# Attention in a transformer block: where value products, the norm and the fillers stand in a head's order

### What is the reference?

```python
mod = (_silu(L0_c) @ L0_wmod).reshape(L0_c.shape[0], 6, 1, -1)
sa, ca, ga, sb, cb, gb = (mod[:, 0], mod[:, 1], mod[:, 2], mod[:, 3], mod[:, 4], mod[:, 5])
ga = (2 * (ga >= 0) - 1) * jnp.maximum(jnp.abs(ga), 0.25)
gb = (2 * (gb >= 0) - 1) * jnp.maximum(jnp.abs(gb), 0.25)
h = _layernorm(x, axis=-1) * (1 + ca) + sa
x = x + ga * _L0_attn_ref(h, ...)      # layer norm, q/k/v, softmax(q k^T / 8) v, Wo
h = _layernorm(x, axis=-1) * (1 + cb) + sb
x = x + gb * _L0_ffn_ref(h, ...)       # ternary weights, x rounded to 8 bits
```

### Which lines change?

- The value products are issued later: two of a head (steps 6 and 7) now come behind the scores issued at `b` = 0 of the next head, none at `b` = 1, three each at `b` = 2 and 3. Before it was one at `b` = 0 and 1 and three at `b` = 2 and 3. The wait for VectorE's maximum moves with the first product from `b` = 1 to `b` = 2.
- The fillers: three at `b` = 0 and two at `b` = 1, then the norm, then three. Before: five, the norm, three.
- `pr` has seven places for six; the squares have one place for two. Other buffers move to make room.
- A gate takes three operations of VectorE for five.

```diff
-    pr = sb("pr", [128, 6, 1024], BF16, 160)
+    pr = sb("pr", [128, 7, 1024], BF16, 160)
...
-    sq = sb("sq", [128, 2, 512], BF16, 184)
+    sq = sb("sq", [128, 512], BF16, 206.5)
+    sqp = sb("sqp", [128, 2, 512], BF16, 184)
...
-                if s >= 6:
-                    a.wait_ge(s_pv, s - 5)
-                a.activation(pr[:, s % 6, :], bank2(2 * (s % 3)), AF.Exp,
+                if s >= 7:
+                    a.wait_ge(s_pv, s - 6)
+                a.activation(pr[:, s % 7, :], bank2(2 * (s % 3)), AF.Exp,
...
             def gate(dst, t1, t2, src):
 
-                v.tensor_scalar(t1, src, 0.25, None, ALU.max)
-                v.tensor_scalar(t2, src, -1.0, 0.25, ALU.mult, ALU.max)
+                v.tensor_scalar(t1, src, 0.0, 0.5, ALU.is_ge, ALU.subtract)
                 v.drain()
-                v.scalar_tensor_tensor(t1, src, 0.0, t1, ALU.is_ge, ALU.mult)
-                v.scalar_tensor_tensor(t2, src, 0.0, t2, ALU.is_lt, ALU.mult)
+                v.scalar_tensor_tensor(t2, src, 4.0, t1, ALU.mult, ALU.mult)
                 v.drain()
-                return v.tensor_tensor(dst, t1, t2, ALU.subtract)
+                return v.scalar_tensor_tensor(dst, t2, 0.5, t1, ALU.max, ALU.mult)
...
-                    v.tensor_tensor(sq[:, h % 2, :], st, st, ALU.mult).then_inc(s_sqr, 1)
+                    v.tensor_tensor(sq[:, :], st, st, ALU.mult).then_inc(s_sqr, 1)
...
-                                   pr[:, s % 6, c], start=(j == 0 and h == 0),
+                                   pr[:, s % 7, c], start=(j == 0 and h == 0),
...
-                    t.matmul(PS[:, 6, :], onesb[:, :], sq[:, u % 2, :],
+                    t.matmul(PS[:, 6, :], onesb[:, :], sq[:, :],
...
                     else:
+                        pv(8 * h - 2)
                         pv(8 * h - 1)
-                    fill(h, range(0, 5))
+                    fill(h, range(0, 3))
                 elif b == 1:
+                    fill(h, range(3, 5))
                     norm(h - 1)
                     fill(h, range(5, 8))
+                elif b == 2:
                     if h >= 1:
                         t.wait_ge(s_o, h)
                         if unit(h - 1) is not None:
                             t.wait_ge(s_nm, norms_before(h - 1) + 1)
-                    pv(8 * h)
+                    for s in range(8 * h, 8 * h + 3):
+                        pv(s)
                 else:
-                    if b == 3:
-                        spread(h)
-                    for s in range(8 * h + 3 * b - 5, 8 * h + 3 * b - 2):
+                    spread(h)
+                    for s in range(8 * h + 3, 8 * h + 6):
                         pv(s)
             t.wait_ge(s_exp, NS)
+            pv(NS - 2)
             pv(NS - 1)
```

More of the change, by code:

```diff
@@ L69, in build_nc @@
     macc0 = sb("macc0", [128, D], F32, 156)
-    pr = sb("pr", [128, 6, 1024], BF16, 160)
+    pr = sb("pr", [128, 7, 1024], BF16, 160)
     acc = sb("acc", [128, 2 * D], F32, 160)
-    ot = sb("ot", [128, 2, 512], F32, 172)
-    rt = sb("rt", [128, 2, 512], F32, 176)
+    ot = sb("ot", [128, 2, 512], F32, 174)
+    rt = sb("rt", [128, 2, 512], F32, 178)
     ca1 = sb("ca1", [128, D], F32, 168)
@@ L76, in build_nc @@
     yr = sb("yr", [128, 3, D], BF16, 176)
-    macc1 = sb("macc1", [128, D], F32, 180)
-    enc = sb("enc", [128, D], I32, 180)
-    sq = sb("sq", [128, 2, 512], BF16, 184)
+    macc1 = sb("macc1", [128, D], F32, 182)
+    enc = sb("enc", [128, D], I32, 182)
+    sq = sb("sq", [128, 512], BF16, 206.5)
+    sqp = sb("sqp", [128, 2, 512], BF16, 184)
     gt2 = sb("gt2", [128, 512], F32, 190)
@@ L136, in build_nc @@
     rsc = small("rsc", [128, NT], F32)
-    assert cur[0] <= 207 * KB, cur[0] / KB
+    assert cur[0] <= 206.5 * KB, cur[0] / KB
     PS = nc.psum_tensor("PS", [128, 8, 512], F32).__enter__()
@@ L540, in _ @@
                     v.wait_ge(s_kqe, n + 1)
-                    v.tensor_tensor(sq[:, 0, :], k_st[:, 0, c], k_st[:, 0, c], ALU.mult
+                    v.tensor_tensor(sqp[:, 0, :], k_st[:, 0, c], k_st[:, 0, c], ALU.mult
                                     ).then_inc(s_sqr, 1)
@@ L546, in _ @@
                         v.wait_ge(s_kqe, n + 2)
-                        v.tensor_tensor(sq[:, 1, :], q_st[:, 0, c], q_st[:, 0, c], ALU.mult
+                        v.tensor_tensor(sqp[:, 1, :], q_st[:, 0, c], q_st[:, 0, c], ALU.mult
                                         ).then_inc(s_sqr, 1)
@@ L774, in _ @@
                     t.wait_ge(s_sqr, (0, 2, 4, 5)[b] + j + 1)
-                    t.matmul(PS[:, 6 + j, :], onesb[:, :], sq[:, j, :], start=True, stop=True
+                    t.matmul(PS[:, 6 + j, :], onesb[:, :], sqp[:, j, :], start=True, stop=True
                              ).then_inc(s_np, 1)
```

### What did one profiled run look like?

The page is one execution under the profiler, slowest core; times in us unless marked ns, Lnnn a source line. Parts: engine busy times, 40 slices in busy tenths (PEclk is TensorE's granted clock), DMA queues, the critical chain, the costliest instruction groups (busy, mean ns, idle before and its releaser), DMA issues.

```text
span 900.4 us, 12087 instructions; the slowest of 8 cores (895.4 to 900.4 us)
## 1 busy us (share of the span) xinstructions
PE 720.2 (80%) x3365; PEld 247.6 (27%) x3432; DVE 615.5 (68%) x921; ACT 668.2 (74%) x815; POOL 86.6 (10%) x86
## 2 busy tenths in 40 slices
PE   0204669999899979988998999999998877879876
PEld 0101224322222223322222222222222222324332
DVE  3699772255667687777776676777656576688885
ACT  0056454699999987997998999999999994554452
POOL 1210000010010010001011000000000100233331
PEclk9956789999999999999999999999999999889998
DMA  8998352130051233224117212121100331355434
GB/s 221 308 165 209 78 71 45 33 81 8 16 99 62 83 68 68 61 81 80 55 42 173 76 40 36 30 48 36 24 12 13 130 116 65 94 152 164 144 102 163
DMA packets 84096, 79.96 MB, mean 89 GB/s; under 512 B 63168, under 2 KB 71360, under 8 KB 83008
## 3 DMA queue, kind: packets, MB, share of 16 engines
q1 hardware_dynamic: 59024, 50.35, 20.6%
q0 software_dynamic: 25008, 28.85, 14.9%
HBM read 60.31 MB, written 8.39 MB: 76 GB/s over the span
## 4 chain that ended last, share of the span: by engine, by line
PE 55%; DVE 20%; issue 10%; ACT 6%; DMA 4%; DVEq 2%; SPq 1%; another core or an unknown queue 1%; ACTq 0%
PE PS L809 24%; PE PS L799 14%; PE PS L827 6%; PE PS L751 5%; DMA wst<-wmod 3%; ACT pr L409 2%; DVE hr L728 2%; DVE hr L731 2%; DVE nq L627 2%; DVE x L698 2%; DVE nk L627 2%; PE PS L837 2%; ACT jkb L424 2%; PE PS L921 1%; DVE rt L571 1%
## 5 line engine op out<-in xcount | busy, mean ns | idle before, releaser
L409 ACT ACTIVATE pr<-PS,negB 128x1024 bf16<-128x1024 f32 x512 | 525.4, 1123 | 39.0 <-PE PS L800 37.6
L809 PE MATMUL PS<-pr,vt 128*128 128x512 bf16 x987 | 259.7, 384 | 24.1 <-DVE nq L627 9.3
L809 PEld LDWEIGHTS PS<-pr,vt 128*128 128x128 bf16 x1024 | 81.5, 98 | 193.6 <-issue 133.8
L827 PE MATMUL PS<-x2T,wqk 128*128 128x512 bf16 x461 | 118.6, 379 | 7.9 <-issue 3.2
L570 DVE COPY ot<-PS 64x512 f32<-64x512 f32 x64 | 44.1, 688 | 114.7 <-PE PS L809 113.5
L577 DVE RECIPROCAL rt<-rt 128x256 f32<-128x256 f32 x64 | 111.6, 1745 | 0.3
L799 PE MATMUL PS<-q_st,k_st 64*128 64x512 bf16 x256 | 77.4, 383 | 10.6 <-ACT pr L409 7.5
L799 PE MATMUL PS<-q_sw,k_sw 64*128 64x512 bf16 x256 | 77.1, 381 | 5.1 <-ACT pr L409 5.0
L800 PE MATMUL PS<-q_sw,k_sw 64*128 64x512 bf16 x256 | 78.0, 385 | 0.0
L800 PE MATMUL PS<-q_st,k_st 64*128 64x512 bf16 x256 | 77.5, 383 | 0.0
L921 PE MATMUL PS<-wtf,qT 128*128 128x512 bf16 x250 | 60.1, 393 | 18.3 <-DVE x L705 17.9
(11 more groups left out here) (121 smaller groups left out, 742.3 us busy)
## 6 DMA issues: line engine op xcount, KB each, us to landing
wst<-wmod POOLq DMA_DIRECT2D x32, 512.0 KB, 4.1
wst<-wmod SPq DMA_DIRECT2D x8, 1024.0 KB, 8.9
xt<-x SPq DMA_DIRECT2D x16, 512.0 KB, 9.3
xr<-x SPq DMA_DIRECT2D x16, 512.0 KB, 3.4
out<-x SPq DMA_DIRECT2D x16, 512.0 KB, 3.2
q_sw<-q_st SPq DMA_DIRECT2D x64, 64.0 KB, 2.0
wos<-wo POOLq DMA_DIRECT2D x8, 512.0 KB, 4.7
wqk<-wq POOLq DMA_DIRECT2D x8, 256.0 KB, 6.0
```

Of the source, the lines that this page charges most:

```text
L409: a.activation(pr[:, s % 6, :], bank2(2 * (s % 3)), AF.Exp, bias=negB[:, 4 * (p % 2) + qb:4 * (p % 2) + qb + 1], scale=0.125).then_inc(s_e ...
L809: ins = t.matmul(PS[:, 6, :], vt[:, j + 8 * h, p % 4, m], pr[:, s % 6, c], start=(j == 0 and h == 0), stop=(j == 7 and h == 1))
L827: ins = t.matmul(PS[:, 7, :], wqk[:, up % 2, w, k, :], x2T[:, k, ub * 512:(ub + 1) * 512], start=(k == 0), stop=(k == 7))
```

### How fast was the old version?

| | |
|---|---|
| time, median of 3 (lowest to highest) | 902.65 us (901.73 to 902.94) |
| the profiled execution | 901.95 us, span 900.4 us |
| PE busy | 720.2 us (80%) |
| ACT busy | 668.2 us (74%) |
| DVE busy | 615.5 us (68%) |
| chain that ended last | PE 55%, DVE 20%, issue 10%, ACT 6%, DMA 4% |
| spans of the cores | 895.4 to 900.4 us |
| mean granted TensorE clock | 0.951 to 0.961 |

### What was predicted before the run?

The prediction took ScalarE's 512 exponentials (525.4 us) to set the time through the 64 heads, with idle time mostly ending at TensorE's scores. From 902.65 us, minus 24 (19 plus 5), plus 0.4: about 879 us, range 872 to 890.

### Faster or slower?

The edit saved 2.6% of the run time.

The changed kernel takes 878.59 us (median; 877.08 to 880.02), the kernel before 902.19 us beside it. The ratio is 0.9739, 95% interval 0.9719 to 0.9759: faster by 23.6 us. The profiled execution took 878.58 us with a span of 877.0 us (before: 901.95 and 900.4).

What follows compares the result with a forecast made beforehand.

Steps and rivals of the forecast that it cites:

- Plain heads: Some 45 heads without gates or modulation rows: each gives back nearly all of ScalarE's lost 0.47 us, 19 us in all.
- Heads with gates: Heads where VectorE adds modulation rows and gates: the rest of ScalarE's 37.6 us idle shrinks by perhaps a third, 5 us.
- The end: Behind the last exponential: one more value product is carried there, adding 0.4 us.
- The seventh place: Seventh buffer place for the probabilities: keeps the later value products from stopping ScalarE; no size given.
- The spread of the work: TensorE's four stretches in a head: all come to about 8.0 to 8.1 us, just under ScalarE's 8.15.
- the fillers' place: TensorE's first stretch: two fillers ahead of the norm, nine matmul slots kept; norm between fillers adds handovers; no separate gain.
- The way to the slower side: TensorE handovers and VectorE's nearly full queue stretch 58 heads by 0.12 us beyond 8.62: about 910 us; chance of slower 0.06.

### Why was the prediction right, and where its terms were off?

The main cause: before the change TensorE stood still once in each head for VectorE's maximum of the norm (57 times, 17.6 us in all), with the next scores queued behind a value product that needed it. ScalarE then lost 0.47 us in each head without a new bound to compute. The change lets the next scores go out first. It took the kernel from 902.19 to 878.59 us (0.9739, 0.9719 to 0.9759). With the wait alone put back ahead of those scores, and every matmul left in its new place, the kernel took 896.96 us: about 19 us of the gain hang on it.

The prediction gave 879 us, from 872 to 890, as a sum of 19 us from plain heads, 5 us from heads with gates, and 0.4 us back at the end. The time is right; three of its terms were not of the size that was measured, and they cancel, so that the total came out within 1 us is in part luck.

- Plain heads. The forecast was nearly all of 0.47 us in some 45 heads, 19 us. The timeline before has 36 such waits, 16.4 us, and that after three, 1.4 us: 15 us. The loss per head was right and the count too high, because ScalarE spends three small operations on a new bound in about half the heads, and there TensorE's longer head (8.62 us) was hidden.
- Heads with gates. The forecast was 5 us, put at perhaps a third of ScalarE's other waits. ScalarE's waits in and around these heads fell from 18 to 10 us, 8 us. The term left out TensorE's clock. Before the change the granted clock fell behind TensorE's waits for VectorE at two of the gates on all eight cores (0.71 over the five microseconds around a wait of 2.89 us), after it at neither. With the gate of five operations put back alone the kernel took 885.35 us (0.9817, 0.978 to 0.9855), by the medians some 7 us more than with three, while VectorE's work differs by 4.4 us. In that kernel TensorE waits 2.67 us for VectorE at one gate, its granted clock over the ten microseconds around that wait is 0.66, and a wait of ScalarE behind it is 2.92 us instead of 0.60. How much of the 7 us is the clock's and how much the longer wait's stays open. The Trainium skill, in "TensorE: Matmul & The Clock Gate", section "What's actually happening", says that the default state is throttled, and that activity releases the throttle; the trace agrees in that the granted clock is 0.50 from 328 to 334 us, behind the wait, with 0.58 us for a matmul of 512 columns, and 1.00 again from 336 us, after TensorE has worked on, with 0.38 us.
- The end. The forecast was 0.4 us for one more value product behind the last exponential; that part came to nothing that shows (150.1 us from the last exponential to the end before, 149.9 after). Instead 1.95 us were given back in the last six heads on the slowest core. They have neither fillers nor norm, and since the change no value product in their second stretch either, so TensorE is idle for 1.40 us at a time, its granted clock is 0.72 in two stretches of 6 us, and ScalarE waits. With the order of before in these six heads alone the clock is 1.00 in both stretches, ScalarE doesn't wait in them, and the kernel took 876.62 us (0.9714, 0.9696 to 0.9732). Over all eight cores the clock falls in these heads 6 times before the change, 16 times after it and 7 times with the order of before put back, and ScalarE waits 0.5, 1.6 and 0.8 us a core there. The order makes the falls more frequent and isn't their only cause; the gain of some 2 us is not resolved by the times, whose intervals overlap.
- The start. The first exponential begins 1.7 us earlier, which is part of the 23.4 us between the two profiled executions and stood in no term.
- The seventh place. The prediction said that it keeps the later value products from stopping ScalarE, and gave it no price. It carries everything: with six places and the rest of the change the kernel took 903.61 us (1.0024, 1.0006 to 1.0042), with ScalarE waiting 32.3 us in all for value products. Before the change such waits came to 0.4 us. The place is worth something only together with the later products.
- The spread of the work. The prediction put TensorE's four stretches at 8.0 to 8.1 us, just under ScalarE's 8.15. That step failed. The stretches measure 2.16, 2.13 and twice 1.94 us, 8.17 in sum, and ScalarE alone needs less than 8.15: in the last heads before the change 32 exponentials ran in 32.30 us, 8.08 for eight. So in plain heads TensorE still sets the pace, now by about 0.1 us a head instead of 0.47, and goes through four such heads without waiting for an exponential. There is nothing to spare. Therefore the two fillers ahead of the norm are no detail. With the norm first and all five behind it, TensorE waited 0.56 us a head for VectorE to copy the bank out, and the kernel took 895.45 us (0.9929, 0.9907 to 0.995). The prediction named the fillers' place only as a step and as a risk, and missed that nearly as much hangs on it as on the wait for the maximum.
- The way to the slower side, more handovers and a full queue of VectorE beyond 8.62 us a head, didn't come about. The stretch with the norm between fillers is 2.13 us where about 2.0 was forecast, and no more: 34 exponentials of plain heads ran in 34.88 us.

Moving the first value product with its wait alone, with seven places and the old gate, gave 891.59 us (0.9896, 0.9862 to 0.9931). It cleared the plain heads of their waits (one of 0.40 to 0.49 us is left of 36), but a head is 8.27 us there, and the waits in the heads with gates were left. So the parts don't add: 19 us hang on the wait, 17 on the fillers' place and 26 on the seventh place when each is taken away singly, out of 24 in all, because each removal alone makes an engine stand still once in nearly every head (TensorE 55 and 57 times, ScalarE 53 times).

Left open: the first exponential starts 1.7 us earlier than before (163.90 for 165.61 us on the slowest core). Averaged over the eight cores it starts at 163.7 us before the change, at 162.3 after it, and at 161.7 to 162.5 in the six variants. The diff shows nothing of the change that acts there except through addresses, and it wasn't tried apart; nor was the single place for the squares.

### What carries over to other kernels?

Where two engines are level over a period, look in each stretch for the point at which one waits for the answer to its own earlier instruction, and queue what the other engine needs ahead of that wait. Then count the buffers again: work that is moved later holds its inputs longer, and here one more buffer made the difference between the whole gain and none. Look also at heads or turns that lack the usual filler work, as an order that fits the full ones can leave a hole in them.

### What did the runs show of the hardware that I had not expected?

A wait of TensorE cost more than its own length here. With the gate of five operations put back alone, one wait was 2.67 us instead of 1.40; behind it the granted clock was 0.66 over ten microseconds, matmuls of 512 columns took 0.58 to 0.63 us instead of 0.38, and ScalarE's next wait was 2.92 us instead of 0.60. The two levels that the clock moves between are 2.4 and 1.2 GHz.

The length of the wait doesn't tell it alone. The fall behind that wait came on all eight cores; behind a wait of 2.96 to 3.03 us in the same kernel it came on one of the eight. Waits of some 1.4 us at the gates of the changed kernel left the clock at 1.00 on all eight. In the last heads of that kernel, where an idle time of 1.40 us comes in each head, the clock fell behind some of them and not behind others: on the slowest core it was 0.72 from 697 to 703 and from 714 to 720 us, and 1.00 from 703 to 709. A reading of the clock on one core is therefore not enough to say that an order of work brings a fall or spares it.
